# The context side of the last attention: small products among large ones, the second half among the down products, the key bias added by VectorE

## The chip, the core and the metric

The kernel is one program on one core of a Trainium2 chip. The core has TensorE (PE in the rows; PEld is its weight load), VectorE (DVE), ScalarE (ACT), GpSimd (POOL) and SyncE (SP), which issues the DMAs. The metric is the device time of one execution in microseconds; less is better.

## The reference

A stack of four layers works on x of 8 x 128 tokens with 512 features, in float32. Each layer is a cross-attention to a context of 8 x 128 tokens with 512 features and a feed-forward part, each behind a layer norm and added to x. What matters here is the feed-forward part of the third layer and the attention of the fourth:

```
# third layer, feed-forward: weights in blocks of 4 bits, activations in 16 bits
up, gate = act_qdq(xq @ wu.T), act_qdq(xq @ wg.T)     # act_qdq: scale from the min and max of all
gate = act_qdq(gate * fixed_qdq(sigmoid(gate)))
y = act_qdq(gate * up) @ wd.T                          # 1376 features inside, 512 out
# fourth layer, attention: one head, each batch row of 128 tokens attends to its own context
Q, K = text @ Wq.T + bq, features @ Wk.T + bk
out = softmax(Q K.T / sqrt(512)) @ features
```

## The kernel before, in words

The stages follow each other on the same x, which stays in SBUF. Each engine has its own instruction stream, in an order written out by hand; semaphores tie them together. PSUM is eight banks of 128 x 512 float32.

The fourth layer's attention is rewritten so that all that depends on weights and context alone (the context side) can be made earlier: `combined` is Wk'Wq (`combine`, after both weights are transposed by `turn_weights` and copied by `copy_weights`), `side` is that matrix times the transposed context, with a bias per feature (`side_bias`) added in the copy out of PSUM, and `key_bias` is one number per context token from the key weights, plus one for both biases together. Scores are then only the normalised x times `side`, plus the key bias along the row. These are float32 products, which the trace shows as two records each. The context comes in two halves of 512 tokens, `L3.cT[0]` and `L3.cT[1]`, each loaded into a buffer that an earlier operand leaves.

The context side is made in `ffn2_stage`, in the part between the gate and up products and the down products. There VectorE makes eleven output tiles (`output(c)`, `up_int(c)`) from what ScalarE shifts (`shift_s(c)`, `shift_up(c)`). TensorE has only four pairs of small transposes there (`cross_out`, `cross_back`), which carry the extremes of all partitions to the scale of a quantised tensor; those of O, the output, need the maximum of all tiles. Between them TensorE's stream holds the context side: `combine` for four column blocks, `bias_terms` (32 products of one column and 4 more for both biases, whose operand GpSimd multiplies out), `key_biases` (per half 16 products of one column), four `context_side` products of the first half and two of the second. ScalarE copies each result to SBUF, in its own order: behind `shift_s(c)` and `shift_up(c+2)` of the tiles c = 2 to 5 a combined block, behind tile 6 `copy_bias_terms`, behind tiles 8 to 10 a block of the side.

Then a second block of instructions begins, with the down products: for each of eleven j, TensorE turns a weight block (`turn`), for j = 0 and 1 makes one of the two remaining blocks of the side (`L3.LATE = 2`), and then 12 products for the first four token tiles (`product(j, 0)`); a second pass does the other four tiles. ScalarE shifts (`shift_o`), splits (`hi_o`, `hi_w`) and copies the side; VectorE rounds (`output_int`, `output_lo`, `lo_w`), and at even j quantises the next two weight blocks, which GpSimd scales back (`scale_back`).

`attn3_stage` continues in the same block. VectorE adds the eight results to x (`add_ffn2`), TensorE turns the key bias of all tokens into a row, ScalarE copies the row, and then for each tile b of 128 tokens: `turn_x`, `score` (four products and a fifth that adds the key row), `row_max` on VectorE, `exps` on ScalarE, `turn_p`, `copy_p`, `weigh` (probabilities times the context) and `add_y` with the statistics for the next norm.

## Time and profile before

| what | value |
|---|---|
| runs of the kernel | median 2427.85 us, lowest 2419.33, highest 2430.11 (three runs) |
| the profiled execution | 2424.57 us |
| its span, first to last instruction | 2422.8 us |
| mean granted clock of TensorE | 0.95 |
| TensorE busy over the span | 91% |
| VectorE, ScalarE, GpSimd busy | 64%, 46%, 14% |
| from the last gate and up product to the last down product | some 170 us, near the end |

The shares are means over many stages. What sets the time between two points is read from the timelines of the engines: which of them stands idle, and what ended the idle time (given in brackets at the end of a row, with the engine that released it).

### The profile page before, as it was taken

Reading aid. Unit: us, or ns where it says so; the run is one execution under the profiler, and the core shown is the slowest. Engines: PE = TensorE matmul, PEld = TensorE weight load, DVE = VectorE, ACT = ScalarE, POOL = GpSimd, SP = SyncE. Lnnn points to the kernel's source line nnn. Section 1 sums busy time; section 2 is a strip of 40 time slices with the busy share of each in tenths; the row PEclk is TensorE's granted clock in tenths of the full one; section 3 lists DMA queues with packets and bytes.
Section 4 is the critical chain, followed back from the end, with each engine's and each line's share of the span. In section 5 each row is a group of like instructions: output and inputs, shape, how many; then the busy total and the mean of one; then the engine's idle time right before and its main releaser. Section 6 shows DMA issues by size and latency. Waiting matters only on the chain. (4 is left out here: it accounts for less than half of the span.)

```text
span 2422.8 us, 35034 instructions
## 1 busy us (share of the span) xinstructions
PE 2193.0 (91%) x12166; PEld 1825.6 (75%) x12166; DVE 1545.7 (64%) x3132; ACT 1124.6 (46%) x3300; POOL 330.9 (14%) x429
## 2 busy tenths in 40 slices
PE   4999999999999999998899999999999598799733
PEld 3888888888778877887788898888897477557521
DVE  5666666666744455677466466466467698847599
ACT  4565655665522225662345345345454326634233
POOL 1222222222210000000012002002010120001100
PEclk9999999999999998999899999999999799879876
DMA  4100110010031100000110011001000300001000
GB/s 157 44 19 27 44 44 19 27 45 18 1 117 52 51 2 1 0 27 1 62 44 18 24 39 35 28 18 36 18 1 1 122 22 35 18 18 37 1 1 35
DMA packets 26165, 79.33 MB, mean 33 GB/s; under 512 B 3488, under 2 KB 9376, under 8 KB 20640
## 3 DMA queue, kind: packets, MB, share of 16 engines
q1 hardware_dynamic: 26016, 77.31, 9.3%
q8 instruction: 97, 1.59, 0.3%
q14 instruction: 52, 0.43, 0.1%
HBM read 75.20 MB, written 2.10 MB: 32 GB/s over the span
## 5 line engine op out<-in xcount | busy, mean ns | idle before, releaser
L57 PE MATMUL banks<-m_nT_hi,o_wide_hi 128*128 128x256 f32 (+1 forms) x800 | 264.4, 330 | 6.0 <-DVE o_wide_lo L2096 4.5
L58 PE MATMUL banks<-m_nT_lo,o_wide_hi 128*128 128x256 f32 (+1 forms) x800 | 257.7, 322 | 0.0
L59 PE MATMUL banks<-m_nT_hi,o_wide_lo 128*128 128x256 f32 (+1 forms) x800 | 257.6, 322 | 0.0
L57 PEld LDWEIGHTS banks<-m_nT_hi,o_wide_hi 128*128 128x128 f32 x800 | 151.4, 189 | 22.2 <-DVE o_wide_lo L2096 4.8
L58 PEld LDWEIGHTS banks<-m_nT_lo,o_wide_hi 128*128 128x128 f32 x800 | 151.6, 190 | 15.0
L59 PEld LDWEIGHTS banks<-m_nT_hi,o_wide_lo 128*128 128x128 f32 x800 | 151.2, 189 | 13.3
L1989 ACT ACTIVATE o_wide_hi<-banks 128x1024 fp32r<-128x1024 f32 x64 | 65.8, 1028 | 142.4 <-PE banks L1860 142.4
L656 ACT ACTIVATE a_probs<-a_probs,a_neg_max 128x128 f32<-128x128 f32 x256 | 99.8, 391 | 55.5 <-DVE a_neg_max L775 55.5
L2081 DVE TENSOR_TENSOR o_wide_lo<-banks,o_wide_hi 128x1024 fp32r<-128x1024 f32 x64 | 78.3, 1224 | 68.9 <-ACT o_wide_hi L1989 68.9
L1961 ACT ACTIVATE a_probs<-banks,a_neg_max 128x256 f32<-128x256 f32 x256 | 117.7, 478 | 9.7 <-DVE a_neg_max L2049 9.7
L57 PE MATMUL banks<-a_w_o_hi,a_oT_hi 128*128 128x512 f32 x288 | 115.3, 400 | 4.4 <-DVE a_oT_lo L1483 2.5
L57 PE MATMUL banks<-o_wide_hi,m_nT_hi 128*128 128x512 f32 x256 | 107.8, 421 | 10.9 <-DVE o_wide_lo L735 9.4
L59 PE MATMUL banks<-a_w_o_hi,a_oT_lo 128*128 128x512 f32 x288 | 114.0, 396 | 0.0
L58 PE MATMUL banks<-a_w_o_lo,a_oT_hi 128*128 128x512 f32 x288 | 114.0, 396 | 0.0
L1879 PE MATMUL banks<-a_w_o_hi,a_oT_hi 128*128 128x512 f32 x256 | 101.7, 397 | 2.1 <-ACT a_oT_hi L1999 2.1
L1999 ACT ACTIVATE a_oT_hi<-banks 128x512 fp32r<-128x512 f32 x64 | 38.4, 600 | 139.1 <-PE banks L59 139.1
L58 PE MATMUL banks<-o_wide_lo,m_nT_hi 128*128 128x512 f32 x256 | 102.2, 399 | 0.0
L59 PE MATMUL banks<-o_wide_hi,m_nT_lo 128*128 128x512 f32 x256 | 101.9, 398 | 0.0
L1880 PE MATMUL banks<-a_w_o_lo,a_oT_hi 128*128 128x512 f32 x256 | 101.6, 397 | 0.0
L664 ACT ACTIVATE a_pT_hi<-banks 128x512 fp32r<-128x512 f32 x64 | 38.3, 598 | 130.8 <-PE banks L562 130.8
L2049 DVE TENSOR_REDUCE a_neg_max<-banks 128x4 f32<-128x1024 f32 x64 | 78.3, 1223 | 19.5 <-PE banks L59 18.8
L1084 DVE TENSOR_TENSOR f_prod<-f_gated,banks 128x512 f32<-128x512 f32 x28 | 19.3, 688 | 103.2 <-PE banks L59 103.2
(472 smaller groups left out, 6422.2 us busy)
## 6 DMA issues: line engine op xcount, KB each, us to landing
o_raw<-in_L_xattn_Wq SPq DMA_DIRECT2D x16, 1024.0 KB, 5.0
o_raw_o<-in_L_xattn_Wo SPq DMA_DIRECT2D x16, 1024.0 KB, 4.9
o_raw<-in_L_ffn_Wgu SPq DMA_DIRECT2D x7, 1024.0 KB, 4.9
o_raw_kv<-in_L_xattn_Wkv SPq DMA_DIRECT2D x12, 512.0 KB, 5.6
l_weights<-in_L_ffn_gate_up SPq DMA_DIRECT2D x22, 256.0 KB, 5.9
f_raw_d<-in_L_ffn_Wd SPq DMA_DIRECT2D x7, 512.0 KB, 3.6
l_weights<-in_L_ffn_down SPq DMA_DIRECT2D x11, 256.0 KB, 3.2
m_x<-in_x SPq DMA_DIRECT2D x1, 2048.0 KB, 8.5
```

What stands on the lines that cost most here:

```text
L57: pe.matmul(out, sh, mh, start=first, stop=False)
L58: pe.matmul(out, sh, ml, start=False, stop=False)
L59: return pe.matmul(out, sl, mh, start=False, stop=last)
L656: act.activation(probs[:, h, :], probs[:, h, :], ACT.Exp, bias=neg_max[:, h:h + 1], accum_out=sums[:, h:h + 1]).then_inc(s.exped, 1)
L664: act.activation(pT[0][:], B_PT[:], ACT.Copy).then_inc(s.pT_hi, 1)
L1879: pe.matmul(Y, oT[0][:, tile_of(h)], w_o[0][:, h], start=h == 0, stop=False)
L1880: pe.matmul(Y, oT[0][:, tile_of(h)], w_o[1][:, h], start=False, stop=False)
L1961: act.activation(probs[:, h, :], scores[:, h, :], ACT.Exp, bias=neg_max[:, h:h + 1], accum_out=sums[:, h:h + 1]).then_inc(s.exped, 1)
L1989: act.activation(pT[0], PT, ACT.Copy).then_inc(s.pT_hi, 1)
L1999: act.activation(oT[0][:], O, ACT.Copy).then_inc(s.oT_hi, 1)
L2049: dve.tensor_reduce(neg_max[:], scores, AX.X, ALU.max, negate=True).then_inc(s.max_ready, 1)
L2081: dve.tensor_tensor(pT[1], PT, f32(pT[0]), ALU.subtract).then_inc(s.pT_split, 1)
```

## The change

The 16 products of one column for the key weights are put between the products of `combine`, whose stationary operand they share; those for the side bias stand before the combine and behind its blocks; those for both biases stand before `cross_out(U)`, and GpSimd multiplies their operand out earlier. The key bias is no longer one number per token in a column: the key weights are spread over 128 columns (`spread`, on ScalarE), and four products of 512 columns give for each half the key bias on all partitions. All four blocks of the second half of the side, and its key bias, are made among the down products of the first pass (`L3.LATE = KC`, which is 4), through one PSUM bank. In the attention the key row falls away: VectorE adds the key bias to the scores while it takes the maximum, and writes the (negated) sum to SBUF, from where ScalarE takes the exponential. `score(b+1)` now waits for the maximum of the tile whose bank it overwrites, not for its exponential, and stands behind `turn_p(b)`; `copy_p(b)` stands ahead of `exps(b+1)`. The banks of the transposed weights are dealt out differently.

```diff
@@ -2117,7 +2117,8 @@
-    L3.LATE = 2
+    L3.LATE = KC
+    spread = M.weights[:, 21, :].rearrange("p (k n) -> p k n", k=KC)
@@ -2126,18 +2127,18 @@
-    L3.key_bias = S.sb("key_bias", [P, NB])
+    L3.key_bias = (S.sb("key_bias", [P, HALF])[:], M.weights[:, 21, :])
...
-    LATE_MADE = M.bank[6:8]
-    TURNED_W = [M.bank[i] for i in (0, 1, 2, 3, 7, 4, 5, 0)]
-    SMALL = M.bank[7]
-    OF_SIDE, OF_KEYS, OF_BOTH, KEY_BIAS = slice(0, KC), slice(KC, 2 * KC), slice(2 * KC, 2 * KC + 1), slice(16, 16 + NB)
+    LATE_MADE = M.bank[6]
+    TURNED_W = [M.bank[i] for i in (0, 1, 2, 3, 4, 5, 0, 1)]
+    SMALL = KEY_MADE = M.bank[7]
+    OF_SIDE, OF_KEYS, OF_BOTH = slice(0, KC), slice(KC, 2 * KC), slice(2 * KC, 2 * KC + 1)
@@ -2146,8 +2147,8 @@
-        if t == 2 * KC - 1:
-            pe.wait_ge(L3.w_copied, 1)
+        if t >= KC + 2:
+            pe.wait_ge(L3.w_copied, t - KC - 1)
@@ -2170,43 +2171,55 @@
         for k in range(KC):
             last = pe.matmul(MADE[c], wk[:, k, tile_of(c)], wq[:, k, :], start=k == 0, stop=k == KC - 1)
+            if k < KC - 1:
+                key_weight(pe, c, k)
         last.then_inc(L3.m_made, 1)
+        key_weight(pe, c, KC - 1)
+        if c:
+            side_bias(pe, c)
...
     def copy_combined(act, c):
...
-    def bias_terms(pe):
-        wq, wk = L3.w_by_d
-        pe.wait_ge(L3.bias_loaded, 16)
+    def both_biases(pe):
...
-        for c in range(KC):
-            for k in range(KC):
-                pe.matmul(SMALL[:, c:c + 1], wq[:, k, tile_of(c)], L3.bias[:, 1, k:k + 1], start=k == 0, stop=k == KC - 1)
-        for c in range(KC):
-            for k in range(KC):
-                pe.matmul(SMALL[:, KC + c:KC + c + 1], wk[:, k, tile_of(c)], L3.bias[:, 0, k:k + 1],
-                          start=k == 0, stop=k == KC - 1)
         for k in range(KC):
-            last = pe.matmul(SMALL[:, OF_BOTH], L3.ones[:], L3.bias_product[:, k:k + 1], start=k == 0, stop=k == KC - 1)
-        last.then_inc(L3.small_made, 1)
+            pe.matmul(SMALL[:, OF_BOTH], L3.ones[:], L3.bias_product[:, k:k + 1], start=k == 0, stop=k == KC - 1)
+
+    def side_bias(pe, c):
+        if c == 0:
+            pe.wait_ge(L3.bias_loaded, 16)
+            pe.wait_ge(L3.w_copied, KC)
+        for k in range(KC):
+            last = pe.matmul(SMALL[:, c:c + 1], L3.w_by_d[0][:, k, tile_of(c)], L3.bias[:, 1, k:k + 1],
+                             start=k == 0, stop=k == KC - 1)
+        if c == KC - 1:
+            last.then_inc(L3.small_made, 1)
+
+    def key_weight(pe, c, k):
+        pe.matmul(SMALL[:, KC + c:KC + c + 1], L3.w_by_d[1][:, k, tile_of(c)], L3.bias[:, 0, k:k + 1],
+                  start=k == 0, stop=k == KC - 1)
...
     def copy_bias_terms(act):
...
+        act.wait_ge(L3.small_copied, 3)
+        for k in range(KC):
+            act.activation(spread[:, k, :], L3.ones[:], ACT.Copy, scale=L3.key_weights[:, k:k + 1]).then_inc(L3.spread_made, 1)
...
     def made(half, c):
-        return LATE_MADE[c - KC + L3.LATE] if half and c >= KC - L3.LATE else MADE[c]
+        return LATE_MADE if half and c >= KC - L3.LATE else MADE[c]
...
     def side(pe, half, c):
...
-        if half and c < KC - L3.LATE:
-            pe.wait_ge(L3.side_copied, c + 1)
+        if half:
+            pe.wait_ge(L3.side_copied, KC + c)
         for k in range(KC):
             last = pe.matmul(made(half, c), L3.combined[:, k, tile_of(c)], L3.cT[half][:, k, :],
@@ -2223,21 +2236,20 @@
     def key_biases(pe, half):
-        pe.wait_ge(L3.small_copied, 3)
+        pe.wait_ge(L3.spread_made, KC)
...
-        for b in range(4 * half, 4 * half + 4):
-            for k in range(KC):
-                last = pe.matmul(SMALL[:, 16 + b:17 + b], L3.cT[half][:, k, tile_of(b % 4)], L3.key_weights[:, k:k + 1],
-                                 start=k == 0, stop=k == KC - 1)
+        for k in range(KC):
+            last = pe.matmul(KEY_MADE, spread[:, k, :], L3.cT[half][:, k, :], start=k == 0, stop=k == KC - 1)
         last.then_inc(L3.key_made, 1)
...
-    def copy_key_biases(act):
-        act.wait_ge(L3.key_made, 2)
-        act.activation(L3.key_bias[:], SMALL[:, KEY_BIAS], ACT.Identity, scale=SCALE,
+    def copy_key_biases(act, half):
+        act.wait_ge(L3.key_made, half + 1)
+        act.activation(L3.key_bias[half], KEY_MADE, ACT.Identity, scale=SCALE,
@@ -2427,8 +2439,10 @@
                 for k in range(FIRST_DOWN + 2):
...
-                pool.wait_ge(L3.bias_loaded, 16)
-                pool.tensor_tensor(L3.bias_product[:], L3.bias[:, 0, :], L3.bias[:, 1, :], ALU.mult).then_inc(L3.product_made, 1)
+                    if k == FIRST_DOWN // 2:
+                        pool.wait_ge(L3.bias_loaded, 16)
+                        pool.tensor_tensor(L3.bias_product[:], L3.bias[:, 0, :], L3.bias[:, 1, :],
+                                           ALU.mult).then_inc(L3.product_made, 1)
@@ -2484,24 +2498,27 @@
                         cross_back(G)
...
-                for t in range(2 * KC - 1):
+                for t in range(KC + 2):
                     if t == 2:
...
-                    if t == KC + 1:
+                    if t == KC:
...
+                L3.both_of(pe)
                 cross_out(U)
                 cross_back(U)
-                L3.turn_weights(pe, 2 * KC - 1)
+                for t in range(KC + 2, 2 * KC):
+                    L3.turn_weights(pe, t)
                 cross_out(SG)
                 cross_back(SG)
+                L3.side_bias_of(pe, 0)
                 for c in range(KC):
...
-                L3.bias_terms(pe)
-                for half in range(2):
-                    L3.key_biases(pe, half)
-                    for c in range(KC if half == 0 else KC - L3.LATE):
-                        L3.context_side(pe, half, c)
+                for c in range(KC):
+                    L3.context_side(pe, 0, c)
+                L3.key_biases(pe, 0)
+                for c in range(KC - L3.LATE):
+                    L3.context_side(pe, 1, c)
                 cross_out(O)
                 cross_back(O)
@@ -2588,15 +2605,14 @@
                     if c + 2 < C2:
...
-                    if 2 <= c < KC + 2:
-                        L3.copy_combined(act, c - 2)
-                    if c == KC + 2:
-                        L3.copy_bias_terms(act)
-                    if c >= KC + 4:
-                        L3.copy_context_side(act, c - KC - 4)
-                for n in range(C2 - KC - 4, 2 * KC - L3.LATE):
+                    if 3 <= c < KC + 3:
+                        L3.copy_combined(act, c - 3)
+                L3.copy_bias_terms(act)
+                for n in range(KC):
...
-                L3.copy_key_biases(act)
+                L3.copy_key_biases(act, 0)
+                for n in range(KC, 2 * KC - L3.LATE):
+                    L3.copy_context_side(act, n)
@@ -2819,8 +2835,10 @@
                 if j + 1 < C2:
...
-                if j < L3.LATE:
-                    L3.context_side(pe, 1, KC - L3.LATE + j)
+                if j < KC:
+                    L3.context_side(pe, 1, j)
+                if j == KC:
+                    L3.key_biases(pe, 1)
                 product(j, 0)
             for j in range(C2):
@@ -2849,8 +2867,10 @@
                 if j + 1 < C2:
...
-                if j < L3.LATE:
-                    L3.copy_context_side(act, 2 * KC - L3.LATE + j)
+                if j < KC:
+                    L3.copy_context_side(act, KC + j)
+                if j == KC:
+                    L3.copy_key_biases(act, 1)
...
             for j in range(C2):
@@ -2947,14 +2965,12 @@
...
-                pe.wait_ge(s.exped, b - 1)
-            if b == 0:
-                pe.wait_ge(s.row_made, 1)
+                pe.wait_ge(s.max_ready, b - 1)
-                pe.matmul(SCORES[b % 2][:, 0:P], nT[:, b, tile_of(k)], G[:, k, tile_of(b % 4)], start=k == 0, stop=False)
-            pe.matmul(SCORES[b % 2][:, 0:P], L3.ones[0:1, :], key_row[:, tile_of(b)], start=False, stop=True
-                      ).then_inc(s.scored, 1)
+                last = pe.matmul(SCORES[b % 2][:, 0:P], nT[:, b, tile_of(k)], G[:, k, tile_of(b % 4)],
+                                 start=k == 0, stop=k == KC - 1)
+            last.then_inc(s.scored, 1)
@@ -2974,17 +2990,15 @@
-        pe.wait_ge(M.ffn2_added, NB)
-        for b in range(NB):
-            last = pe.transpose(KEY_ROW[:, b // 4, tile_of(b % 4)], L3.key_bias[:, b:b + 1], M.ident[:])
-        last.then_inc(s.keys_turned, 1)
         score(0)
         for b in range(NB):
             if b + 2 < NB:
...
+            if b == 0:
+                pe.wait_ge(M.ffn2_added, NB)
+            turn_p(b)
             if b + 1 < NB:
                 score(b + 1)
-            turn_p(b)
             weigh(b)
@@ -2998,7 +3012,7 @@
-            act.activation(probs[:, b % 2, :], SCORES[b % 2][:, 0:P], ACT.Exp, bias=neg_max[:, b % 2:b % 2 + 1],
+            act.activation(probs[:, b % 2, :], scores[:, b % 2, :], ACT.Exp, bias=neg_max[:, b % 2:b % 2 + 1], scale=-1.0,
@@ -3012,22 +3026,25 @@
...
-        act.wait_ge(s.keys_turned, 1)
-        act.activation(key_row[:], KEY_ROW.rearrange("p j n -> p (j n)"), ACT.Copy).then_inc(s.row_made, 1)
         exps(0)
         for b in range(NB):
             if b + 2 < NB:
...
+            copy_p(b)
             if b + 1 < NB:
                 exps(b + 1)
-            copy_p(b)
...
         def row_max(b):
...
-            dve.tensor_reduce(neg_max[:, b % 2:b % 2 + 1], SCORES[b % 2][:, 0:P], AX.X, ALU.max,
-                              negate=True).then_inc(s.max_ready, 1)
+            if b == 0:
+                dve.wait_ge(L3.key_copied, 2)
+            if b >= 2:
+                dve.wait_ge(s.exped, b - 1)
+            dve.tensor_tensor_reduce(scores[:, b % 2, :], SCORES[b % 2][:, 0:P], L3.key_bias[b // 4][:, tile_of(b % 4)],
+                                     -1.0, 3.0e38, ALU.add, ALU.min,
+                                     accum_out=neg_max[:, b % 2:b % 2 + 1]).then_inc(s.max_ready, 1)
...
         def invert(b):
@@ -3042,9 +3059,11 @@
         for b in range(4):
...
-        for b in range(4, NB):
-            M.add_ffn2(b)
+        M.add_ffn2(4)
+        M.add_ffn2(5)
         row_max(0)
+        M.add_ffn2(6)
+        M.add_ffn2(7)
...
         for b in range(NB):
```

## Rows read from the trace of the kernel before

**Rows 1.** The page, its first line.
```profile
span 2422.8 us, 35034 instructions
```

**Rows 2.** Timeline of TensorE, context side: start, duration, engine, line, operation, operands, count [idle before].
```profile
2086.34 16.08 PE L2172 MATMUL banks<-l_weights,f_sig 128*128 128x512 f32 x32 [1.80 <-ACT f_sig L2157]
2107.12 6.50 PE L2186 MATMUL banks<-l_bias,l_weights 128*128 128x1 f32 x32 [4.70 <-POOL l_bias_product L2431]
...
2129.39 16.72 PE L2211 MATMUL banks<-l_weights 128*128 128x512 f32 x32
...
2159.75 0.27 PE L2439 MATMUL banks<-m_ident,f_peak 128*2 128x128 f32 x1
```

**Rows 3.** Timeline of VectorE, output tiles 3, 4, 7 and 9 and the last scale.
```profile
2104.09 2.82 DVE L2676 CUSTOM_DVE_ANT_0 f_gate<-f_gate,f2a_up 128x1024 f32<-128x1024 f32 x1
...
2109.53 1.23 DVE L2676 CUSTOM_DVE_ANT_0 f_gate<-f_gate,f2a_up 128x1024 f32<-128x1024 f32 x1
...
2123.64 0.75 DVE L2673 TENSOR_SCALAR f_gate<-f_gate,f_neg_lim 128x1024 f32<-128x1024 f32 x1 [3.27 <-ACT f_gate L2280]
...
2137.70 0.75 DVE L2673 TENSOR_SCALAR f_gate<-f_gate,f_neg_lim 128x1024 f32<-128x1024 f32 x1 [6.27 <-ACT f_gate L2280]
...
2144.44 0.36 DVE L2682 TENSOR_REDUCE f_peak<-f_peaks 128x1 f32<-128x11 f32 x2
2160.06 0.28 DVE L2612 TENSOR_REDUCE f_top<-banks 2x1 f32<-2x128 f32 x1 [15.25 <-PE banks L2439]
```

**Rows 4.** Timeline of GpSimd, the product of the biases.
```profile
2105.79 1.18 POOL L2431 TENSOR_TENSOR l_bias_product<-l_bias 128x4 f32<-128x4 f32 x1
```

**Rows 5.** Windows: length, busy PE, PEld, DVE, ACT, POOL (instructions), clock, DMA, GB/s.
```profile
2108.00:2109.00 1.00, 1.00 (x7) 1.00 (x6) 1.00 (x3) 0.00 (x0) 0.00 (x0) 0.50 0.00 0
...
2186.40:2191.00 4.60, 4.52 (x15) 3.62 (x16) 4.50 (x8) 0.09 (x1) 0.00 (x0) 0.66 0.00 0
...
2213.00:2242.70 29.70, 29.70 (x128) 23.86 (x128) 17.76 (x34) 12.40 (x20) 1.86 (x2) 1.00 0.13 42
...
2251.00:2252.00 1.00, 1.00 (x7) 0.90 (x5) 0.00 (x0) 0.00 (x0) 0.00 (x0) 0.50 0.00 0
```

**Rows 6.** Timeline of TensorE, first down products: weight turning, two side blocks, product of j = 3.
```profile
2163.00 1.94 PE L2803 MATMUL banks<-m_ident,l_weights 128*128 128x128 f32 x8 [2.14 <-PEq L2386]
2164.74 5.75 PE L2211 MATMUL banks<-f_sig,l_weights 128*128 128x512 f32 x8
...
2173.55 3.60 PE L2211 MATMUL banks<-f_sig,l_weights 128*128 128x512 f32 x8
...
2186.48 0.80 PE L57 MATMUL banks<-f_down_hi,m_nT_hi 128*128 128x512 f32 x1 [2.85 <-DVE m_nT_lo L2878]
```

**Rows 7.** Timeline of the attention's front: last down addition, key transposes, first result added.
```profile
2247.55 0.72 DVE L2883 SCALAR_TENSOR_TENSOR m_x<-banks,f_q,m_x 128x512 f32<-128x512 f32 x1
...
2248.32 1.03 PE L2979 MATMUL banks<-m_ident,l_key_bias 128*1 128x128 f32 x8 [2.60 <-DVE m_x L2883]
...
2259.63 0.75 DVE L3039 SCALAR_TENSOR_TENSOR m_x<-banks,a_inv_sums,m_x 128x512 f32<-128x512 f32 x1 [2.84 <-PE banks L2973]
```

**Rows 8.** Timeline of the attention's loop, one tile of eight, and the last addition.
```profile
2267.46 1.12 PE L2973 MATMUL banks<-l_weights,a_pT 128*128 128x512 f32 x2 [1.15 <-ACT a_pT L3008]
...
2268.69 0.75 DVE L3039 SCALAR_TENSOR_TENSOR m_x<-banks,a_inv_sums,m_x 128x512 f32<-128x512 f32 x1 [1.88 <-PE banks L2973]
...
2268.86 1.06 PE L2955 MATMUL banks<-l_weights,a_nT 128*128 128x128 f32 x8
...
2269.48 0.69 DVE L321 BATCH_NORM_STATS2 m_stats<-m_x 128x6 f32<-128x512 f32 x1
...
2270.31 0.52 DVE L372 TENSOR_SCALAR a_xn<-m_x,m_mv,m_factor 128x512 f32<-128x512 f32 x1
...
2270.74 0.28 DVE L3029 TENSOR_REDUCE a_neg_max<-banks 128x1 f32<-128x128 f32 x1
...
2287.30 0.75 DVE L3039 SCALAR_TENSOR_TENSOR m_x<-banks,a_inv_sums,m_x 128x512 f32<-128x512 f32 x1
```

More of the change, by code:

```diff
@@ L2225, in key_biases @@
     def key_biases(pe, half):
-        pe.wait_ge(L3.small_copied, 3)
+        pe.wait_ge(L3.spread_made, KC)
         pe.wait_ge(L3.ctx_loaded[half], 16)
-        for b in range(4 * half, 4 * half + 4):
-            for k in range(KC):
-                last = pe.matmul(SMALL[:, 16 + b:17 + b], L3.cT[half][:, k, tile_of(b % 4)], L3.key_weights[:, k:k + 1],
-                                 start=k == 0, stop=k == KC - 1)
+        for k in range(KC):
+            last = pe.matmul(KEY_MADE, spread[:, k, :], L3.cT[half][:, k, :], start=k == 0, stop=k == KC - 1)
         last.then_inc(L3.key_made, 1)
-    def copy_key_biases(act):
-        act.wait_ge(L3.key_made, 2)
-        act.activation(L3.key_bias[:], SMALL[:, KEY_BIAS], ACT.Identity, scale=SCALE,
+    def copy_key_biases(act, half):
+        act.wait_ge(L3.key_made, half + 1)
+        act.activation(L3.key_bias[half], KEY_MADE, ACT.Identity, scale=SCALE,
                        bias=L3.both_biases[:]).then_inc(L3.key_copied, 1)
     L3.load_ctx, L3.load_features, L3.combine, L3.copy_combined = load_ctx, load_features, combine, copy_combined
-    L3.bias_terms, L3.copy_bias_terms, L3.context_side, L3.copy_context_side = bias_terms, copy_bias_terms, side, copy_side
+    L3.both_of, L3.side_bias_of, L3.copy_bias_terms, L3.context_side, L3.copy_context_side = (
+        both_biases, side_bias, copy_bias_terms, side, copy_side)
     L3.key_biases, L3.copy_key_biases = key_biases, copy_key_biases
@@ L2915, in attn3_stage @@
     nT = S.sb("nT", [P, NB, D])
-    key_row = S.sb("key_row", [1, TOK])
+    scores = S.sb("scores", [P, 2, P])
     neg_max = S.sb("neg_max", [P, 2])
@@ L2921, in attn3_stage @@
     pT = S.sb("pT", [P, 2, P])
-    s.keys_turned, s.row_made = S.sems("keys_turned row_made")
     s.scored, s.max_ready = S.sems("scored max_ready")
@@ L2927, in attn3_stage @@
     TURNED_X, Y, SCORES, PT = M.bank[2:4], M.bank[4:6], M.bank[6:8], M.bank[0:2]
-    KEY_ROW = M.psum[0:1, 0:2, :]
     xn = L3.early_xn + [late_xn[:, b, :] for b in range(4)]
```

4 lines of the change are left out of this document (2 added, 2 removed).

## The prediction

> **What bounds the kernel now.** I read the page first (the span, [rows 1]), then the chain of work that ended last, and from there only the stretch that the diff touches: TensorE's timeline from the combined matrix of the last attention to the end of its scores, then VectorE's, ScalarE's and GpSimd's beside it.
>
> In the quantised feed-forward, before its down products, two rows run side by side. TensorE makes the context side: combined matrix from 2086.34, a wait of 4.70 us for GpSimd's product of the biases, then four groups of one-column products up to 2129.39, then the first context half, and only at 2159.75 the transposes of the last scale (`cross_out(O)`) [rows 2]. VectorE makes the eleven output tiles. It is starved twice by ScalarE, 3.27 and 6.27 us, because ScalarE's queue holds `copy_bias_terms` and `copy_context_side` in front of the next `shift_s`; it is done with its last maximum at 2144.80 (2144.44 + 0.36), and then stands idle 15.25 us until TensorE's transpose [rows 3]. So TensorE's context side ends last there, and it does so twice over: through ScalarE it delays VectorE, and then it makes VectorE wait. Down products start only behind the scale.
>
> In the last attention the path is another. The scores wait for the last addition, eight key-bias transposes at 2248.32 and ScalarE's copy of the row [rows 7]; then each tile goes round a loop of TensorE, VectorE, ScalarE, TensorE, in which `copy_p(b)` stands behind `exps(b+1)` and so behind the row maximum of the next tile [rows 8].
>
> **The change, part by part.**
>
> *One-column products before the side.* The 16 for the key weights go between the combine's own products, 12 of the 16 for the side bias behind them, 4 before the combine and 4 for both biases into an idle gap of TensorE; the 32 for the key biases go away, in place of 2 x 4 products of 512 columns. One such product cost 0.41 us (6.50/16) [rows 2], at the lower clock: granted 0.50, that is 1.2 GHz [rows 5]. Taken at that price, the combine lasts 16.08 + 28 x 0.41 = 27.6 us and ends at 2113.9. The first half costs what it did, 16.72 us [rows 2], to 2130.6. `key_biases(0)` is four products like the last four of the late half, 3.60 us [rows 6]: TensorE is free at 2134.2, earlier if the clock is high.
>
> *Who ends last then.* ScalarE now copies no bias terms until all shifts are issued; the only thing in front of `shift_s(7)` is the fourth combined block, made by 2113.9 at the latest, and VectorE comes to tile 7 at 2120.37 (2123.64 - 3.27) [rows 3]. Both stalls go: 3.27 + 6.27 = 9.54 us. VectorE's last maximum moves to 2135.3, behind TensorE's 2134.2. So the wait that ends last is VectorE's own work, and the idle time before the transpose, 2159.75 - 2144.80 = 14.95 us, goes as well. **Term 1: -24.5 us.** Bounds: if TensorE should be 4 us later than I have it, -20; more than 24.5 only by what VectorE itself saves, next.
>
> *The bias product on GpSimd*, moved up among the weight scalings of the up products. In the kernel before, it ran from 2105.79 for 1.18 us [rows 4], and VectorE's product of tile 3 that began at 2104.09 lasted 2.82 us, to 2106.91, where the same instruction of the next tile took 1.23 [rows 3]; it ends with GpSimd's instruction. I take **0.8 us** off (bounds 0 and 1.18). Its new place is beside the products of the up weights, where TensorE is busy throughout: nothing, or at worst its 1.18 us again. The Trainium skill, "SBUF — State Buffer", section "Who interferes with whom", says that VectorE and GpSimd share one pair of ports as an exclusive lock, so that the loser waits for the whole instruction; by that rule VectorE would be let go when the weight scaling ends and the whole 1.18 us would come back, and the overlap of these two rows agrees with it; the sum would be 0.4 us lower.
>
> *The down stage takes it in.* `side(1, 0..3)` now stand before the products of j = 0 to 3 (before: two of them, at j = 0, 1), and `key_biases(1)` before j = 4. That is 8 + 4 = 12 more products, 3.60/4 = 0.90 us each: 10.8 us [rows 6]. TensorE waited there: 2.85 us before j = 3, for VectorE's quantising of the next weights [rows 6], and the clock then fell for a while (mean 0.66 over 4.6 us, that is 1.6 us lost) [rows 5]. With 3.6 us of new work in front of j = 2, 3 and 4, VectorE and ScalarE are ahead when TensorE comes, so that 2.85 + 1.6 = 4.45 come back, and some tenths from smaller gaps. ScalarE gets two more copies and one for the key biases; each stands before `shift_o(0, j+2)`, which is needed one turn later, so they are covered as long as TensorE's turn (3.6 + 12 x 0.232 = 6.4 us [rows 5, 6]) is longer than theirs. **Term 2: +6.0 us** (10.8 - 4.45 - 0.35). Bounds: 5.0 if all small gaps are filled; 10.8 if nothing comes back; 17.3 if all twelve run like the first four after the scale (5.75/4) [rows 6]. SP's queue: the second context load is issued when the small products are made, well before `side(1, 0)`; the features are still asked for when the last weight of the first pass is turned, with the whole second pass before their use.
>
> *The attention's front.* No key transposes and no row copy. `score(0)` starts when its tile is turned and copied, in the shadow of VectorE's additions. VectorE does `row_max(0)` between additions 5 and 6, where it waits about 1.1 us for the score: addition 7, at 2247.55 [rows 7], comes some 1.6 us later, ending near 2249.8. From there: `turn_p(0)`, `score(1)`, `weigh(0)`, while GpSimd makes the factors; VectorE gets to `add_y(0)` near 2253.8, against 2259.63 [rows 7]: **-5.8 us** (bounds 5.4 and 6.3 by the clock of TensorE).
>
> *The loop.* From `add_y(0)` to `add_y(7)` it took 2287.30 - 2259.63 = 27.7 us for seven tiles [rows 7, 8]. Afterwards `copy_p(b)` no longer waits for the next tile's maximum, and the fifth product per score is gone. VectorE needs for one tile 0.75 + 0.69 + 0.52 [rows 8], some 0.3 of small ones, and the new row maximum. The fused maximum with the bias isn't in the trace of before: not under the plain one's 0.28 [rows 8], and not over the 1.23 of the same form on eight times the columns [rows 3]; I take 0.4, near the plain one, since the size is the same. That makes 2.7 and, with gaps, 2.8 us. TensorE needs no more: 1.06 for the score, 1.12 for the weighing [rows 8] and five transposes. Seven tiles at 2.8 are 19.6, the two pairs of next-stage normalisations 1.0, and TensorE's half clock as before at the front (0.50 [rows 5]) some 1.9: 22.5. **-5.2 us**, bounds 2.0 (clock low for two tiles) and 7.1 (never low). Term 3 in all: **-11.0 us**.
>
> **Sum.** -24.5 - 0.8 + 6.0 - 11.0 = -30.3 us. The profiled execution took 2424.57 us, so 2394.3. The median of the runs shown is 2427.85, 3.3 above it, and the lowest 5.2 below; I forecast **2395 us**.
>
> **Rivals.**
> - *A: TensorE stays the bound in the context side.* One-column products ran at half clock before [rows 5]; scattered through the combine they could keep it down. With all 28 at 0.41 and the 16 large ones at 1.44 like the first after the scale [rows 6], the combine ends at 2120.9; with the side and the key biases at 1.44 as well (20 x 1.44 = 28.8) TensorE is free at 2149.7, 10 us before the row of now: 2424.57 - 10 + 6 - 11 = 2409.6. Against it: the large products are still most of the time, and before they brought the clock up by themselves. A rule of the Trainium skill speaks for it: "TensorE: Matmul & The Clock Gate", section "A second HAM failure mode: psum-queue depth-cycling", tells of a kernel whose small idle gaps between groups of matmuls made the clock go up and down. Chance 0.07.
> - *B: the down stage gives nothing back*, +10.8 to 17.3 instead of 6.0, because ScalarE's copies delay `shift_o` and a new wait replaces the old one: 2399 to 2406. Chance 0.08.
> - *C: the loop of the attention isn't shorter*, because the fused maximum and the changed order only move the wait: only the front's 5.8 remains, 2399.5. Chance 0.07.
> - *D, slower:* in the down stage the wait for ScalarE recurs at every j, and behind each wait TensorE runs at half clock, as it did behind the one at j = 3 [rows 5, 6]. The 264 products of the two passes cost 29.7/128 = 0.232 us at full clock [rows 5]; at half clock each costs 0.232 more, and 131 of them so would eat the 30.3. All of them would give 2394.3 + 61 = 2455. Against it: only one such wait in this stage now, and the second pass has none of the new work. Chance 0.02.
>
> **Chances and range.** The forecast 0.76. A change of 0.5% (12 us) is about what a measurement of this kernel can tell. B and C and most of A are faster by more: faster 0.95, same 0.035, slower 0.015. The range: best ends of all terms give -24.5 - 1.2 + 5.0 - 13.4 = -34.1, 2390.5, less what separates runs from the profile, 2387; upwards B, C and A reach to 2406 and 2410: 2387 to 2410.
>
> **What would show it.** `cross_out(O)` near 2135 with VectorE as what it waits for, and no wait of VectorE for `shift_s`; if TensorE is still in the side there, A. In the down stage no wait before j = 3, the first pass 6 us longer from the scale on; a wait on ScalarE at each j is B or D. From the last down addition to `add_y(7)` there are 39.8 us now (2247.55 to 2287.30); I expect 27, and 32 or more would be C. What would make the whole wrong is a clock that stays at half somewhere in these 170 us.

## The result and the profile after

The changed kernel takes 2386.93 us (median of 4 runs, 2385.35 to 2388.17) against 2423.66 for the kernel before beside it (4 runs): ratio 0.9846, 95% interval 0.9817 to 0.9875, 36.7 us less. The forecast was 2395, range 2387 to 2410: the direction was right, and the gain was 6 us larger than the sum, so that the median lies 0.07 us below the lower end of the range. The profiled execution took 2385.95 us with a span of 2384.2; the span before was 2422.8 [rows 1].

The two profiles had already drifted 1.5 us apart where the change begins, at the combine (2086.34 [rows 2], now 2084.81). All distances below are therefore counted from the combine on. "Addition n" is `add_ffn2(n)`, n from 0 to 7, a block of the side is one `context_side` (four products of 512 columns), and each row of the table ends where the next begins. From the combine to `add_y(7)` it was 200.96 us before (2287.30 - 2086.34 [rows 2, 8]) and is 164.30 now (2249.11 - 2084.81): 36.66 us, all of the difference of the medians.

TensorE's timeline of the changed kernel from the combine into the down products (start, duration, engine, line, operation, operands, records [idle before]):
```profile
2084.81 2.08 PE L2173 MATMUL banks<-l_weights,f_sig 128*128 128x512 f32 x2
...
2089.09 1.11 PE L2173 MATMUL banks<-l_weights,f_sig 128*128 128x512 f32 x2
...
2106.92 13.98 PE L2224 MATMUL banks<-l_weights 128*128 128x512 f32 x32
2120.74 3.60 PE L2242 MATMUL banks<-l_weights 128*128 128x512 f32 x8
2133.41 0.37 PE L2453 MATMUL banks<-m_ident,f_peak 128*2 128x128 f32 x1 [9.08 <-DVEq L2790]
...
2136.81 1.94 PE L2819 MATMUL banks<-m_ident,l_weights 128*128 128x128 f32 x8 [2.14 <-PEq L2398]
2138.54 4.49 PE L2224 MATMUL banks<-f_sig,l_weights 128*128 128x512 f32 x8
...
2146.09 3.60 PE L2224 MATMUL banks<-f_sig,l_weights 128*128 128x512 f32 x8
```
The combine, the first half and the first key biases are through at 2124.3, and then TensorE stands idle 9.08 us in front of `cross_out(O)`: VectorE ends last. Before, TensorE came from its side products straight to that transpose [rows 2]. VectorE's timeline beside it (tile 3, the last maximum, the answer to the transpose):
```profile
2102.57 2.82 DVE L2692 CUSTOM_DVE_ANT_0 f_gate<-f_gate,f2a_up 128x1024 f32<-128x1024 f32 x1
...
2132.94 0.36 DVE L2698 TENSOR_REDUCE f_peak<-f_peaks 128x1 f32<-128x11 f32 x2
2133.82 0.28 DVE L2628 TENSOR_REDUCE f_top<-banks 2x1 f32<-2x128 f32 x1 [0.52 <-PE banks L2453]
```
The waits of 3.27, 6.27 and 15.25 us [rows 3] are gone; 0.52 is left in place of the last. The product of tile 3 still lasts 2.82. GpSimd's timeline has what it lies beside:
```profile
1958.60 0.20 POOL L2444 TENSOR_TENSOR l_bias_product<-l_bias 128x4 f32<-128x4 f32 x1
...
2101.95 2.35 POOL L2286 TENSOR_TENSOR l_weights<-l_weights,f_scale 128x1024 f32<-128x1024 f32 x1 [51.01 <-DVE l_weights L2279]
```

VectorE in the last attention (additions 5 and 7, the fused maximum between them, then `add_y` of tiles 0, 1, 2, 4 and 7):
```profile
2222.41 0.72 DVE L2903 SCALAR_TENSOR_TENSOR m_x<-banks,f_q,m_x 128x512 f32<-128x512 f32 x1
...
2225.17 0.29 DVE L3045 CUSTOM_DVE_ANT_0 a_scores<-banks,l_key_bias 128x128 f32<-128x128 f32 x1 [1.09 <-PE banks L2971]
...
2226.99 0.72 DVE L2903 SCALAR_TENSOR_TENSOR m_x<-banks,f_q,m_x 128x512 f32<-128x512 f32 x1
...
2231.06 0.75 DVE L3056 SCALAR_TENSOR_TENSOR m_x<-banks,a_inv_sums,m_x 128x512 f32<-128x512 f32 x1
...
2234.15 0.75 DVE L3056 SCALAR_TENSOR_TENSOR m_x<-banks,a_inv_sums,m_x 128x512 f32<-128x512 f32 x1 [0.56 <-PE banks L2989]
...
2236.60 0.75 DVE L3056 SCALAR_TENSOR_TENSOR m_x<-banks,a_inv_sums,m_x 128x512 f32<-128x512 f32 x1
...
2241.71 0.75 DVE L3056 SCALAR_TENSOR_TENSOR m_x<-banks,a_inv_sums,m_x 128x512 f32<-128x512 f32 x1 [0.43 <-PE banks L2989]
...
2249.11 0.75 DVE L3056 SCALAR_TENSOR_TENSOR m_x<-banks,a_inv_sums,m_x 128x512 f32<-128x512 f32 x1
```
From the last addition (2226.99) to `add_y(7)` it is 22.1 us, 39.75 before [rows 7, 8]; 27 was expected, 32 or more would have been rival C. The steps of the prediction, each from profile to profile:

| stretch | before | after | measured | forecast |
|---|---|---|---|---|
| combine to `cross_out(O)` | 73.41 | 48.60 | -24.8 | -25.3 (Term 1 and the bias product) |
| to addition 5 | 84.64 | 89.00 | +4.4 | +6.0 (Term 2) |
| to `add_y(0)` | 15.24 | 8.65 | -6.6 | -5.8 (front) |
| to `add_y(7)` | 27.67 | 18.05 | -9.6 | -5.2 (loop) |
| sum | 200.96 | 164.30 | -36.7 | -30.3 |

The loop holds 4.4 of the 6.4 us by which the gain exceeds the sum. The experiments ask why, and whether Term 1 was right for the reason given.

### The profile page after: what moved, and what is told of

It reads as the page before. It is cut to its first block and busy times, and to the rows that moved or that the text cites. A ratio compares the mean times of both kernels' runs of the same rounds, so it can differ in the third digit from the quotient of the medians.

```text
span 2384.2 us, 34913 instructions
## 1 busy us (share of the span) xinstructions
PE 2162.4 (91%) x12094; PEld 1801.9 (76%) x12094; DVE 1544.5 (65%) x3140; ACT 1125.7 (47%) x3304; POOL 329.3 (14%) x429
## 5 line engine op out<-in xcount | busy, mean ns | idle before, releaser
L57 PEld LDWEIGHTS banks<-m_nT_hi,o_wide_hi 128*128 128x128 f32 x800 | 151.1, 189 | 22.5 <-DVE o_wide_lo L2096 4.9
```

The lines of the kernel that those rows point to most:

```text
L57: pe.matmul(out, sh, mh, start=first, stop=False)
```

## The experiments

Times are medians; each ratio is to the kernel before on the same chip (2421.6, 2424.4 or 2425.1 us).

**1. The loop's order put back.** In the changed kernel, last attention:
```diff
 # TensorE
-            turn_p(b)
             if b + 1 < NB:
                 score(b + 1)
+            turn_p(b)
             weigh(b)
 ...
 # ScalarE
-            copy_p(b)
             if b + 1 < NB:
                 exps(b + 1)
+            copy_p(b)
```


> The changed kernel, but in the last attention the old order of TensorE (score of the next tile before the transpose of this one) and of ScalarE (exponential of the next tile before the copy of this one); the fused maximum and the missing fifth product stay. Order theory: the loop became shorter because the copy of a tile's transposed weights no longer stands behind the next tile's maximum and exponential. Put back, a tile takes what it took before less the 0.41 us of the fifth product, about 3.5 us; add_y(0) to add_y(7) is 24 to 25 us instead of 18.05, and the time is 6 us above the changed kernel's 2386.9, about 2393. Clock theory (rival): the loop became shorter because TensorE was at half clock in 3 us of it instead of 11; then the order is worth less than 2 us, add_y(0) to add_y(7) stays under 20 us and the time at 2387 to 2389.

Measured: 2402.28 us, ratio 0.9921 (0.9902 to 0.9939); `add_y(0)` to `add_y(7)` 27.68 us, `add_y(0)` 11.50 us behind addition 5 instead of 8.65. That is 12.5 us of the profile, twice the expectation, and the loop is as long as before although the fifth product and the plain maximum are gone. One turn of this kernel, VectorE's timeline and then ScalarE's:
```profile
2252.57 0.75 DVE L3056 SCALAR_TENSOR_TENSOR m_x<-banks,a_inv_sums,m_x 128x512 f32<-128x512 f32 x1 [1.90 <-PE banks L2989]
2253.36 0.69 DVE L321 BATCH_NORM_STATS2 m_stats<-m_x 128x6 f32<-128x512 f32 x1
...
2254.21 0.29 DVE L3045 CUSTOM_DVE_ANT_0 a_scores<-banks,l_weights 128x128 f32<-128x128 f32 x1
...
2256.48 0.75 DVE L3056 SCALAR_TENSOR_TENSOR m_x<-banks,a_inv_sums,m_x 128x512 f32<-128x512 f32 x1 [1.90 <-PE banks L2989]
```
```profile
2254.54 0.40 ACT L3015 ACTIVATE a_probs<-a_scores,a_neg_max 128x128 f32<-128x128 f32 x1 [1.00 <-DVE a_neg_max L3045]
...
2254.94 0.26 ACT L3022 ACTIVATE a_pT<-banks 128x128 f32<-128x128 f32 x1
```
The circuit, the chain of waits that leads from one `add_y` to the next, closes: from `add_y` to the maximum 1.64 us, because VectorE's statistics stand ahead of it; to the exponential 0.33; to the copy of the *previous* tile 0.40; then TensorE's weighing, which that copy releases, and 1.54 us later the next `add_y`. Together 3.91 us, the period before too (3.82 and 3.91 for the last full tiles). The score with its fifth product is not in this circuit, which is why I was wrong to subtract 0.41.

In front of the loop the same order costs 2.85 us (11.50 against 8.65). TensorE transposes tile 0 and weighs it only 3 us later:
```profile
2230.26 0.27 PE L2979 MATMUL banks<-m_ident,a_probs 128*128 128x128 f32 x1
...
2233.24 2.04 PE L2989 MATMUL banks<-l_weights,a_pT 128*128 128x512 f32 x2 [2.71 <-issue]
```
Between them ScalarE's `copy_p(0)` (2232.89) stands behind `exps(1)` (2232.49), and that waits for VectorE's maximum of tile 1 (2232.16).

**2. The order alone**, on the kernel before:
```diff
 # TensorE
+            turn_p(b)
             if b + 1 < NB:
                 score(b + 1)
-            turn_p(b)
             weigh(b)
 ...
 # ScalarE
+            copy_p(b)
             if b + 1 < NB:
                 exps(b + 1)
-            copy_p(b)
```

> The kernel before, with one part of the change alone: in the last attention the new order of TensorE (transpose of this tile's weights ahead of the next score) and of ScalarE (copy of this tile ahead of the next exponential). The key-bias row, its fifth product per score and the plain row maximum stay. Order theory, after the run that put the order back: the order alone carries the loop. VectorE needs about 2.4 us a tile, TensorE with the fifth product 0.44 + 0.17 + 1.39 + 0.9 = 2.9, so add_y(0) to add_y(7) falls from 27.7 to 20 or 21 us, the first add_y comes 2 to 3 us sooner after the last down addition, and the time is 9 to 10 us below 2421.6, about 2412. Rival: the order pays only together with the fused maximum, which copies the scores to SBUF and frees their bank earlier; then the loop stays above 24 us and the time above 2416.

Measured: 2416.23 us, ratio 0.9964 (0.9950 to 0.9979); the loop 23.17 us, between the two expectations. The tiles took 5.50, 3.74, 2.91, 2.91, 2.90, 2.52 and 2.69 us: the 2.9 of TensorE's work is there, but only from the third tile on. The windows of this kernel (length, busy PE, PEld, DVE, ACT, POOL, clock, DMA share, GB/s):
```profile
2256.00:2262.00 6.00, 6.00 (x21) 4.41 (x20) 2.89 (x7) 1.22 (x4) 0.00 (x0) 0.50 0.00 0
2262.00:2264.00 2.00, 2.00 (x13) 1.79 (x11) 1.60 (x4) 0.77 (x2) 0.00 (x0) 0.75 0.00 0
```
TensorE is busy throughout and still at 0.50, that is 1.2 GHz. So, from profile to profile, the order is worth 12.5 us with the rest of the change around it and 4.9 alone (loop 4.50, front 0.37). Of the difference 5.1 us lie in the loop and 2.5 in the front. Against the changed kernel, 3.7 of the 5.1 are in the first two tiles, where the clock is still low, and 1.4 in the others, where TensorE has a fifth product for each score. That these two are the causes is read from the tiles; no run takes apart the fifth product, the plain maximum and the old wait of the score for the exponential.

**3. The early product alone.** On the kernel before, GpSimd's product of the biases moved up:
```diff
                     scale_back(pool, s, W, weights[:, slots_of(k), :], k, k % 2)
-                pool.wait_ge(L3.bias_loaded, 16)
-                pool.tensor_tensor(L3.bias_product[:], ...)
+                    if k == FIRST_DOWN // 2:
+                        pool.wait_ge(L3.bias_loaded, 16)
+                        pool.tensor_tensor(L3.bias_product[:], ...)
```


> The kernel before, with one part of the change alone: GpSimd's product of the two biases stands among the scalings of the up weights. Theory (TensorE's context side ends last there): its wait of 4.70 us for that product goes, and the scale comes 4.7 us earlier, up to 9 if TensorE, no longer idle there, makes the one-column products behind it at full clock; time 2415 to 2419 against 2423.7. Rival (VectorE's own work and its stalls set the scale): under 1 us. For VectorE's product of output tile 3: by the prediction's term it falls from 2.82 us to about 2.0; if what it stands beside is GpSimd's scaling of the weights and not the product of the biases, it stays at 2.8.

Measured: 2407.24 us, ratio 0.9948 (0.9930 to 0.9966), 14 us. Combine to `cross_out(O)` is 60.19 us instead of 73.41, 13.2 us less, where the wait was 4.70. TensorE's timeline and windows of this kernel:
```profile
2101.61 3.63 PE L2186 MATMUL banks<-l_bias,l_weights 128*128 128x1 f32 x32
2105.10 5.29 PE L2189 MATMUL banks<-l_bias,f_sig 128*128 128x1 f32 x32
```
```profile
2101.00:2105.00 4.00, 4.00 (x34) 3.58 (x32) 3.93 (x4) 3.15 (x4) 2.14 (x1) 1.00 0.00 0
2105.00:2110.00 5.00, 5.00 (x34) 5.00 (x34) 4.93 (x6) 0.00 (x0) 0.22 (x1) 0.69 0.00 0
2110.00:2112.00 2.00, 2.00 (x10) 2.00 (x10) 1.97 (x5) 0.00 (x0) 0.00 (x0) 0.50 0.00 0
```
Without the wait the first 16 one-column products cost 3.63 us, 6.50 before [rows 2]. Then the clock falls to 0.50 although TensorE is busy all the time. Counted from start to start on TensorE, 4.9 of the 13.2 us are the wait, 4.5 the 32 one-column products behind it, 0.4 the first half of the side, and the last 3.4 come at the one-column products and the two blocks of the second half, first in the kernel before, then here:
```profile
2145.95 4.42 PE L2230 MATMUL banks<-l_key_weights,f_sig 128*128 128x1 f32 x32
2150.24 9.68 PE L2211 MATMUL banks<-f_sig,l_weights 128*128 128x512 f32 x16
```
```profile
2135.47 3.63 PE L2230 MATMUL banks<-l_key_weights,f_sig 128*128 128x1 f32 x32
2138.96 7.11 PE L2211 MATMUL banks<-f_sig,l_weights 128*128 128x512 f32 x16
```
Before, the clock fell in that block too (0.82 from 2146 to 2150); here it did not. Experiment 8 has the early product and that fall together, and there 9.9 us are left of the 13.2, so the 3.4 need not come from the wait. VectorE's tiles follow each other without a wait for `shift_s`, though in this kernel ScalarE's copies still stand between its shifts. Tile 3's product lasts 2.82 again, with no product of the biases near it.

**4. ScalarE's copies put back between its shifts**, in the changed kernel:
```diff
-                    if 3 <= c < KC + 3:
-                        L3.copy_combined(act, c - 3)
-                L3.copy_bias_terms(act)
-                for n in range(KC):
+                    if 2 <= c < KC + 2:
+                        L3.copy_combined(act, c - 2)
+                    if c == KC + 2:
+                        L3.copy_bias_terms(act)
+                    if c >= KC + 4:
+                        L3.copy_context_side(act, c - KC - 4)
+                for n in range(C2 - KC - 4, KC):
```


> The changed kernel, but ScalarE's copies of the combined matrix, the bias terms and the first three blocks of the context side stand between its shifts as they did before. Order theory (the prediction's sentence): VectorE's two stalls went because ScalarE's copies stand behind its shifts; put back, most of 3.27 + 6.27 us of stalls returns, the transposes of the last scale come 6 to 9.5 us later than 2133.4, and the time is about 2393 to 2396. Rival: the stalls went because TensorE is through with what is copied much sooner (combined matrix and bias terms at 2106.9 instead of 2129.4, third side block at 2117.4, while VectorE comes to its last tile at 2129.6); then no stall over 0.5 us returns, the transposes stay within 0.5 us of 2133.4 and the time at 2387.

Measured: 2385.81 us, ratio 0.9847 (0.9829 to 0.9866); combine to `cross_out(O)` 48.62 us against 48.60. The rival holds: the order of ScalarE's queue, which the prediction gave as the reason for the end of VectorE's stalls, is worth nothing once TensorE delivers early. Experiment 3 shows the same from the other side: old order, earlier delivery, no stall.

**5. The one-column products in one block** behind the combine, in the changed kernel:
```diff
-            if k < KC - 1:
-                key_weight(pe, c, k)
         last.then_inc(L3.m_made, 1)
-        key_weight(pe, c, KC - 1)
-        if c:
-            side_bias(pe, c)
+        if c == KC - 1:   # all 16 key_weight, then side_bias 1..3
```


> The changed kernel, but the 16 one-column products for the key weights and 12 for the side bias stand in one block behind the combine instead of among its products. Theory, from the run with the early product alone (there the clock fell in a block of one-column products without any idle time): the granted clock falls to 0.50 in that block, and the first block of the side starts at half clock too; TensorE is free some 3 to 4 us later than 2124.3, which is inside its idle 9.08 us, so the last scale and the time stay where they are (2387, within 2 us). Rival: it was the 4.70 us of idle time alone that cooled TensorE; then the clock stays 1.00 through the block and TensorE is free within 0.7 us of 2124.3.

Measured: 2387.99 us, ratio 0.9849 (0.9827 to 0.9871). Windows of this kernel, the block from 2097.9 to 2104.8 and the side behind it:
```profile
2097.90:2101.40 3.50, 3.50 (x33) 3.48 (x32) 3.43 (x4) 3.50 (x5) 2.30 (x1) 1.00 0.00 0
2101.40:2104.80 3.40, 3.40 (x27) 3.40 (x26) 3.37 (x5) 3.40 (x5) 0.05 (x1) 0.78 0.00 0
2104.80:2108.00 3.20, 3.20 (x5) 1.48 (x6) 3.13 (x5) 3.17 (x9) 0.00 (x0) 0.50 0.60 148
```
The clock falls in the block, without any idle time before it; the side takes 16.64 us instead of 13.98, and TensorE's idle time before `cross_out(O)` is 5.70 instead of 9.08: 3.4 us later, all of it inside the idle time, combine to `cross_out(O)` 48.60. With the products interleaved the clock stayed up, and here that costs or gives nothing.

**6. Blocks moved back into the idle 9.08 us.** The changed kernel with `LATE = 2`, and the three blocks that remain (two of the side, and the key biases as the third) before the products of j = 0, 1, 2 (first run) or 0, 2, 4 (second):
```diff
-    L3.LATE = KC
+    L3.LATE = 2
-                if j < KC:
-                    L3.context_side(pe, 1, j)
-                if j == KC:
+                if j in (0, 2):                                        # first run: if j < L3.LATE
+                    L3.context_side(pe, 1, KC - L3.LATE + j // 2)
+                if j == 4:                                             # first run: if j == L3.LATE
                     L3.key_biases(pe, 1)
 ... # ScalarE's copies of these blocks move with them
```


> The changed kernel, but only two blocks of the second half (and the second key biases) are made among the down products, the first two already in TensorE's idle 9.08 us ahead of the last scale. Theory: they fit there (2 x 3.6 = 7.2 us, TensorE done at 2131.5, VectorE's last maximum at 2133.3), and the first pass of the down products, whose turns TensorE alone sets, is 7.2 us shorter: 2379.7 against 2386.9. Rival: with two turns fewer to hide in, VectorE's quantising of the next weights comes late again as it did before the change (2.85 us of wait at the fourth product and 1.6 us of slow clock behind it), and only 3 us are left: 2384. If the blocks ahead of the scale delay it, nothing is left.

> As the run with two blocks ahead of the scale, but the three that are left among the down products stand before the products of j = 0, 2 and 4 instead of 0, 1 and 2. Theory: there 2.76 us came back as a wait before j = 5, for VectorE, which had stood 3.54 us behind ScalarE's copy of a block at j = 1 and then had the quantising of the next weights at j = 4 without a block to cover it. With a block at each of the three quantisings that wait goes, and at most 0.7 us before j = 1 comes for it: the first addition of the second half 6.5 us earlier after the scale than in the changed kernel (84.0 us there, 79.4 with blocks at 0, 1, 2), 77.5; time about 2380. Rival: VectorE is the bound of this pass anyway and the wait only moves to another j: 79 us or more, time as before, 2382 to 2384.

Measured, first run: 2382.58 us, ratio 0.9837 (0.9822 to 0.9853); `cross_out(O)` not delayed (48.62), the stretch from the down weights' turning to addition 4 79.37 instead of 83.99 us: 4.6 of the 7.2. VectorE's wait for ScalarE's shift, which stands behind a block's copy, and TensorE's wait for VectorE further on in the same pass:
```profile
2159.34 0.49 DVE L2298 TENSOR_SCALAR f_gate<-f_gate,f_q 128x512 f32<-128x512 f32 x1 [3.54 <-ACT f_gate L2292]
```
```profile
2177.01 0.50 PE L57 MATMUL banks<-f_down_hi,m_nT_hi 128*128 128x512 f32 x1 [2.76 <-DVE m_nT_lo L2898]
```
Second run: 2381.35 us, ratio 0.9813 (0.9793 to 0.9833), 77.97 us in the same stretch; TensorE's waits for VectorE in the first pass are two and 1.1 us together, so the long wait hangs on where the blocks stand. To compare it with the changed kernel, both ran once more beside each other.

> The changed kernel itself, on the same chip as the version with two blocks ahead of the scale and three at j = 0, 2, 4, so that the two can be compared: 0.985 of before, combine to last add_y 164.3 us.

> The version with two blocks ahead of the scale and three before the products of j = 0, 2 and 4, beside the changed kernel. From the profiles (158.05 against 164.30 us from the combine to the last add_y) it should be 6 us faster, 0.9825 of before. Rival: the 5.6 us between the medians of the two runs so far are the difference between chips, and beside each other they agree within 2 us.

Measured: 2391.13 us (0.9853, 0.9837 to 0.9869) for the changed kernel and 2383.85 (0.9829, 0.9816 to 0.9843) for the version with the spread blocks: 7.3 us apart, and its five runs (2380.29 to 2385.68) all lie below the four of the changed kernel (2386.36 to 2392.58), though the intervals of the two ratios overlap a little. Combine to `add_y(7)` 158.16 against 164.26 us. It beats both kernels.

**7. The first maximum behind the additions** 6 and 7, in the changed kernel:
```diff
-        row_max(0)
         M.add_ffn2(6)
         M.add_ffn2(7)
+        row_max(0)
```

> The changed kernel, but VectorE makes the first row maximum of the last attention behind the additions 6 and 7 and not between 5 and 6. By the prediction's reading VectorE waits 1.1 us there for the score; without that wait addition 7 comes 1.5 us sooner, but the first exponential and the transpose behind it come later than addition 7: first add_y between 0.5 us sooner and 1 us later than 2231.06, no difference in time. Rival: the early maximum is what shortens the front, and add_y(0) comes 1.5 us or more later, with the clock low for longer.

Measured: 2388.3 us, ratio 0.9846 (0.9827 to 0.9866); `add_y(0)` 9.05 us behind addition 5 instead of 8.65. No difference in time; the early maximum is not what shortened the front.

**8. The early product and the order together**: the kernel before with the diffs of experiments 2 and 3.

> The kernel before with two small parts of the change together: the early product of the biases and the new order in the last attention. If they act in different stretches and add up, the combine to the last add_y is 16.6 + 6.3 us shorter than the 200.96 us of before (they were 184.33 and 194.69 alone), 178.1, and the time about 22 us below before, 0.991; of the changed kernel's 36.7 us (200.96 - 164.30) some 14 us would be left for moving the blocks, the products of 512 columns for the key biases and the fused maximum together. Rival: the order pays only while the attention's front is as it is after a late scale, or the other way round; then the sum is short by 3 us or more.

Measured: 2405.18 us, ratio 0.9919 (0.9897 to 0.9941); combine to `add_y(7)` 180.26 instead of 178.1. The shortfall need not be a conflict of the two: combine to `cross_out(O)` took 63.54 us, 60.19 in experiment 3 with the same instructions, and the clock shows where. First this kernel, then that of experiment 3, at the 16 one-column products of the second half:
```profile
2136.00:2140.00 4.00, 4.00 (x29) 3.76 (x29) 0.00 (x0) 0.69 (x1) 0.00 (x0) 0.81 0.00 0
2140.00:2144.00 4.00, 4.00 (x9) 2.41 (x10) 0.00 (x0) 0.00 (x0) 0.00 (x0) 0.50 0.00 0
```
```profile
2136.00:2140.00 4.00, 4.00 (x31) 3.52 (x31) 0.00 (x0) 0.36 (x1) 0.00 (x0) 1.00 0.00 0
```
The same block let the clock fall in one execution and not in the other, 3.35 us: 1.2 in the block itself and 2.2 in the two blocks of the side behind it. The loop was shorter than alone (20.61 us against 23.17), also by its first tiles.

## Why the prediction was right or wrong

**Term 1 (-24.5): right in size, wrong in one reason.** `cross_out(O)` waits for VectorE, as forecast, and came 24.8 us earlier. But the stalls did not end because ScalarE's queue was reordered (experiment 4); they ended because the combined matrix and the bias terms are through by 2106.9 (experiments 3 and 4 together). And GpSimd's product alone, moved in the kernel before, is worth 13.2 us in one execution and 9.9 in another (experiments 3 and 8); the prediction names it only as a wait of 4.70 us. The rest of the 9.9 is the low clock [rows 5] at which the products behind the wait ran. The sum survived because it was read from VectorE's end and not added up from TensorE's pieces. I priced the one-column products at half clock; interleaved they ran at 1.00 from 2089.1 on, and TensorE was through some 8 us earlier than I had it (2124.3 plus the drift of 1.5, against 2134.2), which the idle time swallowed.

**The bias product (-0.8): failed, 0.** The 2.82 us [rows 3] lie beside GpSimd's weight scaling, with or without the product of the biases. After the change the scaling ends at 2104.30 and VectorE's product 1.09 us later, nearly its own 1.23. The small product takes 0.20 us by itself: its 1.18 [rows 4] was its own wait behind VectorE. The Trainium skill, "SBUF — State Buffer", section "Who interferes with whom", says that the loser of the lock waits for the whole instruction. Both kernels agree with it: before, the scaling ran from 2103.48 for 2.35 us, and VectorE's product ended 1.08 us behind it. What was wrong was my reading of that rule, which gave the wait of the small product to VectorE.

**Term 2 (+6.0): +4.4.** No wait before j = 3, as forecast; the turns with a block follow each other every 6.67 us, TensorE without a gap. The first block took 4.49 us where I had kept the 5.75 [rows 6]. That is 1.3 of the 1.6 us; but this block varies by itself, 4.14 us in experiment 2 and 3.60 in experiments 3 and 8, where its instructions are those of before, so it may be the execution and not the change.

**Term 3, the front (-5.8): -6.6**, as reasoned; experiment 1 gives 2.85 of it to the order, since `copy_p(0)` no longer stands behind `exps(1)`.

**Term 3, the loop (-5.2, bounds 2.0 and 7.1): -9.6. This step put the time outside the range.** The mechanism was right, the copy that no longer waits for the next tile's maximum (experiment 1); the size was not. Seven tiles at 2.8, 1.0 for the next stage's normalisations and 1.9 for half clock made 22.5 us. The tiles took 3.09, 2.45, 2.67, 2.44, 2.42, 2.30 and 2.68, together 18.05. In them VectorE waits for TensorE's weighing 0.56, 0, 0.26, 0.43, 0.41, 0.29 and 0 us, 2.0 in all; its own work is some 2.45 for each of the first three, 2.0 for each of the next three and 2.7 for the last with its normalisations, 16.1 in all. I had charged the 0.52 us of this stage's own normalisation [rows 8] to all seven turns, where only the first three hold one, added up durations that overlap by some hundredths each, and then put the half clock on top, where it cost some 0.6 us in the first tile alone: TensorE stood at 0.50 for 3 us, not for some tiles. The fused maximum (0.29 and 0.08 for its accumulator) was as priced. VectorE's own work alone would have been 2.0 us too short as a bound: in the late turns TensorE is busy for longer, though not without a gap (window of the changed kernel):
```profile
2240.00:2245.00 5.00, 4.79 (x31) 3.40 (x30) 3.98 (x14) 2.43 (x9) 2.93 (x6) 1.00 0.00 2
```
That the time fell just outside the range is chance, 0.07 us where its own runs differ by 2.8; the loop's 4.4 us are not.

**The rivals.** A did not come: TensorE was through 9.08 us early, and interleaved one-column products kept 1.00; the clock fell where they stood in a *block* (experiments 3 and 5). Of the rule cited there (the Trainium skill, "TensorE: Matmul & The Clock Gate", section "A second HAM failure mode: psum-queue depth-cycling") no run here shows the idle gaps: the clock fell in stretches in which the profile has none. B, C and D did not come: no wait on ScalarE set a turn, and 22.1 us is far from C's 32.

**Left open:** why the clock fell in a block of 16 one-column products in one execution and not in the other, and why it stayed at 0.50 through a fully busy TensorE in experiment 2. And the share of the change that the two small edits do not explain (200.96 - 164.30, less the 20.7 us of experiment 8, is 16 us) was not split further into the moved blocks, the 512-column key biases and the fused maximum. Nor was it tested what sets the 2.4 us of a late turn in the changed loop.

## What to carry to other kernels

Price a wait on a shared engine by what follows it as well: 4.70 us of idle TensorE cost 9.9 (13.2 in another execution), because the small products behind it then ran at half clock, and one small instruction moved earlier gave about a third of this change (12 to 14 us between the medians). In a loop over several engines, write out the circuit with the queue order of each engine; what lies outside the circuit (here a product and a copy) gives nothing until the circuit is broken. For the new period, charge each piece of work only to the turns that hold it, take distances between starts and not sums of durations, and do not put on top what falls into waits. When a change leaves an engine idle ahead of a barrier, bring the moved work back into that idle time, and place the rest where another engine's long step needs cover: that was another 6 us here.

## What the runs showed of the hardware that was not expected

- TensorE's granted clock fell from 1.00 to 0.50 while the engine was busy without a gap, in blocks of one-column fp32 products (0.78 and then 0.50 in experiment 5), and not where the same products stood between products of 512 columns (0.99 to 1.00 from 4.3 us behind the start of the combine to the end of the side in all eight profiles with that order). Such a product cost 0.23 us at 1.00 (3.63/16) and 0.41 at 0.50.
- The same instructions met different clocks in different executions: 3.35 us at one block of 16 such products and the side products behind it, experiment 8 against experiment 3.
- A GpSimd product of 128 x 4 elements takes 0.20 us alone and was recorded with 1.18 us behind VectorE's.
